# Graph network on one core: the order of work ahead of the first adjacency product

**Trace summary.** How to read it: one execution, slowest core, us unless ns; L and a number is a source line. 1 busy time by engine, 2 the same in 40 slices (tenths; PEclk the granted TensorE clock), 3 DMA queues, 4 the chain that set the end, 5 groups by cost and what they waited for, 6 DMA issues and landing times.

```text
span 1357.6 us, 18656 instructions
## 1 busy us (share of the span) xinstructions
PE 1262.7 (93%) x6096; PEld 813.0 (60%) x6096; DVE 748.7 (55%) x841; ACT 859.9 (63%) x1032; POOL 191.2 (14%) x248
## 2 busy tenths in 40 slices
PE   7899999999999999999998767659999999999996
PEld 6677744444444444444445555426887788888774
DVE  4777710000000010111018999987988988888996
ACT  3566645555555555565558987725777777777773
POOL 0400000000000000000002588860000000000332
PEclk9999999999999999999999888879999999999998
DMA  8578500000000100000005100148998889999993
GB/s 284 189 277 293 200 1 0 1 0 1 0 1 0 48 1 8 9 8 9 0 9 211 30 23 23 28 127 289 323 321 311 303 313 323 340 338 316 310 322 118
DMA packets 57825, 193.84 MB, mean 143 GB/s; under 512 B 7344, under 2 KB 11184, under 8 KB 57456
## 3 DMA queue, kind: packets, MB, share of 16 engines
q1 hardware_dynamic: 53776, 184.51, 38.9%
q0 software_dynamic: 2704, 6.03, 1.5%
q10 hardware_dynamic: 1296, 2.62, 0.5%
HBM read 189.99 MB, written 3.15 MB: 142 GB/s over the span
## 4 chain that ended last, share of the span: by engine, by line
PE 76%; DVE 9%; POOL 7%; issue 3%; DMA 3%; ACT 1%; SPq 0%; POOLq 0%; DVEq 0%; ACTq 0%
PE ps L802 19%; PE ps L795 16%; PE ps L695 10%; PE ps L693 10%; PE ps L694 10%; DVE top_i L1283 3%; DVE top_v L1281 3%; POOL gather L375 3%; DMA raw_cheb<-in_adj_t 2%; POOL plane_x L395 1%; POOL exp_stage L390 1%; PE ps L710 1%; DVE lo_cheb L1042 1%; PE ps L843 1%; PE ps L811 1%
## 5 line engine op out<-in xcount | busy, mean ns | idle before, releaser
L516 ACT ACTIVATE probs<-ps 128x1024 f32<-128x1024 f32 x288 | 273.0, 1029 | 209.4 <-PE ps L795 209.4
L1042 DVE TENSOR_TENSOR lo_cheb<-raw_cheb,hi_cheb 128x1024 fp32r<-128x1024 f32 x253 | 308.0, 1242 | 39.4 <-ACT hi_cheb L425 34.1
L425 ACT ACTIVATE hi_cheb<-raw_cheb 128x1024 fp32r<-128x1024 f32 x253 | 266.2, 1059 | 100.1 <-PE ps L695 67.5
L802 PE MATMUL ps<-probs,v_rows 128*64 128x512 f32 x1152 | 265.7, 600 | 0.0
L802 PEld LDWEIGHTS ps<-probs,v_rows 128*64 128x64 f32 x1152 | 75.2, 136 | 150.8 <-issue 118.3
L795 PE MATMUL ps<-q_hi,k_hi 64*128 64x512 f32 x576 | 125.3, 432 | 1.5 <-DVE q_lo L1042 1.5
L693 PE MATMUL ps<-hi_cheb,a_hi 128*128 128x512 f32 x288 | 118.1, 410 | 0.0
L795 PE MATMUL ps<-q_lo,k_hi 64*128 64x512 f32 x576 | 113.8, 392 | 0.0
L795 PE MATMUL ps<-q_hi,k_lo 64*128 64x512 f32 x576 | 113.3, 390 | 0.0
L695 PE MATMUL ps<-hi_cheb,a_lo 128*128 128x512 f32 x288 | 112.6, 391 | 0.0
L694 PE MATMUL ps<-lo_cheb,a_hi 128*128 128x512 f32 x288 | 112.4, 390 | 0.0
(11 more groups left out here) (160 smaller groups left out, 1792.8 us busy)
## 6 DMA issues: line engine op xcount, KB each, us to landing
raw_cheb<-in_adj_t SPq DMA_DIRECT2D x264, 512.0 KB, 5.3
raw_front<-in_adj_t SPq DMA_DIRECT2D x72, 512.0 KB, 4.8
adj_kept<-in_adj_t SPq DMA_DIRECT2D x6, 512.0 KB, 9.7
plane_x<-in_x_cols SPq DMA_DIRECT2D x6, 256.0 KB, 5.4
xh<-in_x_rows SPq DMA_DIRECT2D x1, 1536.0 KB, 10.7
plane_x<-in_x_rows ACTq DMA_DIRECT2D x1, 1536.0 KB, 7.6
y_scratch<-y_rows SPq DMA_DIRECT2D x6, 256.0 KB, 2.7
out_rows<-out_stage POOLq DMA_DIRECT2D x5, 256.0 KB, 4.4
```

What stands on the lines that cost most here:

```text
L425: return act.activation(dst, src, ACT.Copy)
L516: act.activation(probs[g % PROBS], ps[:, HEADS * s * TW:HEADS * (s + 1) * TW], ACT.Tanh).then_inc(tanh_done, 1)
L802: mm = pe.matmul(bank(6)[h * DH:(h + 1) * DH, :], v_rows[b][:, g * P + h * DH:g * P + (h + 1) * DH], probs[g % PROBS][:, h * TW:(h + 1) * TW],
L1042: return dve.tensor_tensor(out=dst, in0=a, in1=b.bitcast(F32), op=ALU.subtract)
```

**Starting point.**

| | us |
|---|---|
| median of 3 runs | 1357.88 (1355.95 to 1359.34) |
| the profiled execution's own time | 1359.25 |
| its span in the trace | 1357.6 |
| TensorE matmuls busy | 1262.7 (93%) |
| ScalarE busy | 859.9 (63%) |
| VectorE busy | 748.7 (55%) |
| GpSimd busy | 191.2 (14%) |

**Reference program.**

```python
# x: 3072 x 128, adj: 3072 x 3072, all f32
corr = x @ x.T
corr = corr / jnp.linalg.norm(corr, axis=1, keepdims=True)
h0, h1, h2 = jnp.split(x @ w_h.T, 3, axis=-1)
f0, f1 = jnp.split((adj + corr) @ h0 @ w_hf.T, 2, axis=-1)
y = h2 + relu(f0 + h1) * f1
# then: two attention layers (tanh scores), the three nearest rows by cosine, a layer norm,
# two Chebyshev convolutions with adj (two products with adj each), a layer norm
```

**Modification.** x's rows are loaded first, in six pieces with a semaphore each, and x's columns after them. x^T x is accumulated in 128 columns (without h0) as the pieces come in, and x^T h0 is formed as (x^T x) w0, one 128 x 128 product. h0, and x times both, run tile by tile, two tiles of h0 ahead; ScalarE and VectorE follow tile by tile, with the first splits of adj between them. GpSimd takes the inverse norms in two halves of three tiles. The other weights are loaded by ScalarE's queue one after each of the chunks 4 to 11 of the first tile, and TensorE waits for them after that tile. The gate's products stand ahead of chunk 3, not 2.

```diff
@@ -128,7 +127,7 @@
         k_lo = [at(f"k_lo{b}", 36 * b + 12, N, F32R) for b in range(LAYERS)]
         v_rows = [at(f"v_rows{b}", 36 * b + 24, N) for b in range(LAYERS)]
-        xh = cols(at("xh", 36, 2 * N)[:, :], 2 * P)
+        x_rows_s, corr = at("x_rows_s", 36, N), at("corr", 48, N)
         raws_front = [at(f"raw_front{i}", 60 + 4 * i, CW) for i in range(RAWS)]
         hi_front = [at(f"hi_front{i}", 84 + 4 * i, CW, F32R) for i in range(SPLITS)]
         lo_front = [at(f"lo_front{i}", 100 + 4 * i, CW, F32R) for i in range(SPLITS)]
...
@@ -284,10 +287,11 @@
                     sp.wait_ge(lo_kept, split_no(n_pass, t, c) + 1)
                 fetch(n_pass, t, c, adj_in[c % RAWS])
+            for t in range(TILES):
+                sp.dma_start(x_rows_s[:, t * TW:(t + 1) * TW], x_rows_d[:, t * TW:(t + 1) * TW]).then_inc(rows_in[t], 16)
             sp.dma_start(wh_s[:, :], w_h).then_inc(loaded_first, 16)
             for t in range(TILES):
                 sp.dma_start(plane_x[:, t * TW:(t + 1) * TW], x_cols_d[:, t * TW:(t + 1) * TW]).then_inc(x_in[t], 16)
-            sp.dma_start(xh[:, :, 0:P], cols(x_rows_d)).then_inc(rows_in, 16)
             for n_pass in range(1 + 2 * LAYERS):
                 if n_pass == 1:
                     with sp.Fori(0, TILES) as t:
...
@@ -331,15 +335,17 @@
             pool.wait_ge(consts_set, 1)
-            pool.wait_ge(uc_summed, BLOCKS // 2)
-            inv_root(inv_norm[:, :], squares[:, :], BLOCKS).then_inc(norm_kept, 1)
-            pool.wait_ge(norm_kept, 1)
-            pool.wait_ge(uc_kept, BLOCKS // 2)
-            for t in range(TILES):
-                part = xh[:, BPT * t:BPT * (t + 1), P:2 * P]
-                scale = inv_norm[:, BPT * t:BPT * (t + 1)].unsqueeze(2).to_broadcast([P, BPT, P])
-                pool.tensor_tensor(out=part, in0=part, in1=scale, op=ALU.mult).then_inc(corr_scaled, 1)
+            for half in range(2):
+                pool.wait_ge(uc_summed, TILES // 2 * (half + 1))
+                some = slice(BLOCKS // 2 * half, BLOCKS // 2 * (half + 1))
+                inv_root(inv_norm[:, some], squares[:, some], BLOCKS // 2).then_inc(norm_kept, 1)
+                pool.wait_ge(norm_kept, half + 1)
+                pool.wait_ge(uc_kept, TILES // 2 * (half + 1))
+                for t in range(TILES // 2 * half, TILES // 2 * (half + 1)):
+                    part = cols(corr[:, t * TW:(t + 1) * TW])
+                    scale = inv_norm[:, BPT * t:BPT * (t + 1)].unsqueeze(2).to_broadcast([P, BPT, P])
+                    pool.tensor_tensor(out=part, in0=part, in1=scale, op=ALU.mult).then_inc(corr_scaled, 1)
             with pool.Fori(0, TILES) as t:
...
@@ -435,23 +441,29 @@
                 copy(his[c % SPLITS][:, :], raw_chunk(n_pass, t, c)).then_inc(hi_kept, 1)
+            def h0_hi_of(g):
+                act.wait_ge(h0_ready, g + 1)
+                copy(h0_hi[:, g * TW:(g + 1) * TW], h0_bank(g)).then_inc(h0_split, 1)
+            def gram_of(k):
+                act.wait_ge(gram_ready, k + 1)
+                copy(gram[:, k * P:(k + 1) * P], bank(6 + k)[:, 0:P]).then_inc(gram_kept, 1)
+            def corr_of(g):
+                act.wait_ge(uc_squared, g + 1)
+                copy(cols(corr[:, g * TW:(g + 1) * TW]), uc_blocks(g)[:, :, P:2 * P]).then_inc(uc_kept, 1)
+            gram_of(0)
+            h0_hi_of(0)
+            gram_of(1)
+            h0_hi_of(1)
             for g in range(TILES):
-                act.wait_ge(h0_ready, g + 1)
-                copy(h0_hi[:, g * TW:(g + 1) * TW], bank(g)).then_inc(h0_split, 1)
-            for dst, src in ((whf_s, w_hf), (wq_s, wq), (wk_s, wk), (wv_s, wv), (ffn_s, ffn_w), (ffnb_s, ffn_b),
-                             (cheb_s, cheb_w), (chebb_s, cheb_b)):
-                act.dma_start(dst[:, :], src).then_inc(loaded, 16)
-            for c in range(SPLITS):
-                high_part(0, 0, c, hi_front)
-            act.wait_ge(gram_ready, 1)
-            copy(gram[:, :], bank(6)[:, 0:2 * P]).then_inc(gram_kept, 1)
-            for i in range(BLOCKS // 2):
-                act.wait_ge(uc_squared, i + 1)
-                copy(xh[:, 2 * i:2 * i + 2, P:2 * P], cols(bank(uc_bank(i)), 2 * P)[:, :, P:2 * P]).then_inc(
-                    uc_kept, 1)
+                if g + 2 < TILES:
+                    h0_hi_of(g + 2)
+                corr_of(g)
+                if g >= 2:
+                    high_part(0, 0, g - 2, hi_front)
             def gate_relu_of(tau):
                 act.wait_ge(gate_ready, 2 * tau + CREDIT + 1)
...
@@ -468,9 +480,13 @@
                 act.wait_ge(kv_ready, 2 * tau + CREDIT + 2)
                 copy(v_rows[0][:, tile(tau)], ps[:, tile(tau)]).then_inc(v0_kept, 1)
+            weights = ((whf_s, w_hf), (wq_s, wq), (wk_s, wk), (wv_s, wv), (ffn_s, ffn_w), (ffnb_s, ffn_b),
+                       (cheb_s, cheb_w), (chebb_s, cheb_b))
             for c in range(CHUNKS):
                 if c >= SPLITS:
                     high_part(0, 0, c, hi_front)
+                    dst, src = weights[c - SPLITS]
+                    act.dma_start(dst[:, :], src).then_inc(loaded, 16)
                 for i in range(TILES):
                     if c == min(9 + i, CHUNKS - 1):
                         act.wait_ge(corr_turned, i + 1)
...
@@ -711,32 +727,42 @@
                 return mm
-            pe.wait_ge(loaded_first, 16)
             for j in range(BLOCKS):
                 if j % BPT == 0:
-                    pe.wait_ge(x_in[j // BPT], 16)
-                mm = pe.matmul(ps[:, j * P:(j + 1) * P], plane_x[:, j * P:(j + 1) * P], wh_s[:, 0:P],
-                               start=True, stop=True)
-                if j % BPT == BPT - 1:
-                    mm.then_inc(h0_ready, 1)
-            pe.wait_ge(rows_in, 16)
-            for j in range(BLOCKS):
-                if j % BPT == 0:
-                    pe.wait_ge(h0_kept, j // BPT + 1)
-                mm = pe.matmul(bank(6)[:, 0:2 * P], xh[:, j, 0:P], xh[:, j, :], start=(j == 0), stop=(j == BLOCKS - 1))
+                    pe.wait_ge(rows_in[j // BPT], 16)
+                rows = x_rows_s[:, j * P:(j + 1) * P]
+                mm = pe.matmul(bank(6)[:, 0:P], rows, rows, start=(j == 0), stop=(j == BLOCKS - 1))
             mm.then_inc(gram_ready, 1)
-            pe.wait_ge(gram_kept, 1)
-            for i in range(BLOCKS // 2):
-                if i >= UC_BANKS:
-                    pe.wait_ge(uc_kept, i - UC_BANKS + 1)
-                for k in range(2):
-                    j = 2 * i + k
-                    mm = pe.matmul(bank(uc_bank(i))[:, k * 2 * P:(k + 1) * 2 * P], plane_x[:, j * P:(j + 1) * P], gram[:, :],
+            def h0_of(g):
+                pe.wait_ge(x_in[g], 16)
+                if g >= 2:
+                    pe.wait_ge(h0_kept, g - 1)
+                for q in range(BPT):
+                    j = BPT * g + q
+                    mm = pe.matmul(h0_bank(g)[:, q * P:(q + 1) * P], plane_x[:, j * P:(j + 1) * P], wh_s[:, 0:P],
+                                   start=True, stop=True)
+                mm.then_inc(h0_ready, 1)
+            def uc_of(g):
+                if g >= 2:
+                    pe.wait_ge(uc_kept, g - 1)
+                for q in range(BPT):
+                    j = BPT * g + q
+                    mm = pe.matmul(uc_blocks(g)[:, q, :], plane_x[:, j * P:(j + 1) * P], gram[:, :],
                                    start=True, stop=True)
                 mm.then_inc(uc_ready, 1)
+            pe.wait_ge(loaded_first, 16)
+            h0_of(0)
+            pe.wait_ge(gram_kept, 1)
+            pe.matmul(bank(7)[:, 0:P], gram[:, 0:P], wh_s[:, 0:P], start=True, stop=True).then_inc(gram_ready, 1)
+            h0_of(1)
+            pe.wait_ge(gram_kept, 2)
+            for g in range(TILES):
+                if g + 2 < TILES:
+                    h0_of(g + 2)
+                uc_of(g)
             def gate_of(tau):
...
@@ -761,22 +787,23 @@
                 mm.then_inc(kv_ready, 1)
             front = (h0_hi, h0_lo, hi_front, lo_front)
-            pe.wait_ge(loaded, 16 * 8)
+            pe.wait_ge(h0_kept, TILES)
             pe.wait_ge(ident_set, 2)
             for c in range(CHUNKS):
                 i = c - 5
                 if 0 <= i < TILES:
-                    pe.wait_ge(uc_kept, BLOCKS // 2)
+                    pe.wait_ge(uc_kept, TILES)
                     pe.wait_ge(corr_scaled, i + 1)
                     for q in range(BPT):
-                        mm = pe.transpose(bank(2 + i)[:, q * P:(q + 1) * P], xh[:, BPT * i + q, P:2 * P], ident[:, :])
+                        mm = pe.transpose(bank(2 + i)[:, q * P:(q + 1) * P], corr[:, (BPT * i + q) * P:(BPT * i + q + 1) * P], ident[:, :])
                     mm.then_inc(corr_turned, 1)
                 adj_chunk(0, 0, c, *front)
             pe.wait_ge(corr_kept, TILES)
+            pe.wait_ge(loaded, 16 * 8)
             with pe.Fori(1, TILES) as t:
                 for c in range(CHUNKS):
-                    if c == 2:
```

(45 more changed lines are left out.)

**Predicted.** TensorE was taken as the limit, behind a serial chain before the first chunk; the second tile 10 to 11 us earlier plus most of 2.6 us at the gate gave about 12.5 us: 1345.3 us, 1340 to 1351 in 8 of 10.

**Effect.** Faster: a run takes 0.92% less time than it did.

The changed kernel took 1345.57 us (median of 4 runs, 1343.31 to 1346.85) against 1357.81 us of the kernel before on the same chip: ratio 0.9908, 95% interval 0.9893 to 0.9923, or about 12.2 us less. The profiled execution took 1345.22 us, with a span of 1343.5 us.

A forecast was written before the change was run, and what follows sets the result against it.

The forecast's parts named there:

- The gram (x^T x) starts when the first rows land, about 4.5 us, and ends at 11.5: Front: x^T x starts at about 4.5 us instead of 14.94; half the columns, about 6 us, stretched by a slow start.
- slow and bound by arrival: Start of x^T x: first eight 128-column products took 2.04 us against 5.26 for the next forty, so the end is 11.5.
- The front ends near 29.5 us, 9 earlier: After the gram: h0 about 6 us, small product with copies 1.2, products with the gram 10.6; some 9 us earlier.
- The first tile takes 20 to 21 us: First tile, 22 us before: minus 2.1 for scaled rows, plus some 3 for low parts; second tile starts near 50.
- other waits shrink: First tile: unnamed further waits get shorter, no size given, leading to the estimate of 20 to 21 us.
- The later gate takes away most of the 2.6 us of waits: Tiles with a gate: the later gate removes most of the 2.6 us that TensorE waits for VectorE's sum.
- What is saved reaches the end: Later stages depend on TensorE's chain alone, so the saving should reach the end, together about 12.5 us.
- The way to be slower: First tile: loaded VectorE delays every chunk, TensorE stays slow; costs the 12 us and 5 more, about 1363; slower 0.03.

**Why the prediction was right in its total, and where its terms were off.**

The forecast was 1345.3 us, between 1340 and 1351; the median is 1345.57. The main cause of the outcome is the shorter chain ahead of the first chunk, and in it the order of the loads. With the gate (the first small products of the tile before, formed between the chunks of the next tile) put back at its old place, the new front alone took 1348.32 us, 0.9934 of the kernel before, about 9 of the 12 us. With only the loads of x's rows put back behind its columns, 5.5 us of the gain were lost by the medians (6.2 by the ratios), and the first chunk started at 34.97 us instead of 29.11 (37.94 before). So of the 8.8 us ahead of the first chunk 5.9 are due to the load order and 3.0 to the rest of the new front, which no run takes apart. The moved gate is the second cause: alone in the kernel before it brought 4.6 us, of which the trace puts 3.9 in the tiles with a gate, and putting it back cost 2.8 us by the medians (3.5 by the ratios).

Step by step:

- *The gram (x^T x) starts when the first rows land, about 4.5 us, and ends at 11.5.* It started at 3.63 and ended at 12.18. The end was near by luck: it took 8.55 us, not 7, and began 0.9 us earlier. The forecast called the start slow and bound by arrival. It was slow, but not bound by arrival: all rows lay in place at 8.4 us, with more than half of the instructions still to start, and with the rows loaded last the same 48 instructions took 8.48 us. TensorE's own slow start sets the pace, one instruction every 0.21 us for the first 6 us and then one every 0.11.
- *The front ends near 29.5 us, 9 earlier.* Right: the products with the gram ended at 29.47 us, and the first chunk started at 29.11 us against 37.94, 8.8 us earlier.
- *The first tile takes 20 to 21 us.* This step failed: it took 23.5 us, from 29.11 to 52.61, and the second tile came 7.6 us earlier, not 10 to 11. The forecast took 2.1 us off for the scaled rows, put some 3 us on for the low parts, and then took more off because "other waits shrink". In the kernel before there was hardly another wait to shrink: this tile took 22.3 us, with 2.1 of waiting for the scaled rows and 0.33 ahead of the next tile, so 19.9 us of products. The changed kernel has the same work, 20.1 us, plus 0.95 and 0.79 us for low parts and 1.61 us for a load that the forecast didn't see: the change moved the weights into the first tile, and TensorE waits for all eight ahead of the second. The size of that wait is in part chance. The last load took 7.8 us to land in this execution and 6.7 to 7.2 in three others of the new front; in two of those TensorE waited 0.76 and 0.87 us for it. With the wait moved to the gate the second tile started at 51.05 us, but the load had landed at 50.8 there.
- *The later gate takes away most of the 2.6 us of waits.* Too small. In the two traces 3.9 us came off between the second tile's start and the last h2 product. A later tile shortened from 22.24 to 21.59 us, by 0.65, where its recorded wait is only 0.4. The wait is counted from the modelled end of the product before it, and in a stream without a stop the next product starts before that end: the gate's first product started 0.79 us behind the start of the last chunk product (85.74 to 86.53 us), and 0.23 behind it in the changed kernel (78.20 to 78.43). That is 0.56 us, and the gate's first product, two instructions, took 0.1 us longer behind the stop (0.95 against 0.85 us to the start of the next), which makes up the 0.65.
- *What is saved reaches the end.* Right: the first cosine product, 700 us into the run, came 12.4 us earlier.

So the front, the largest term, held, and the rest of the total was luck: some 3 us too many in the first tile met 2 us too few at the gate. The remaining microsecond came by the clock where attention starts. Between the first score and the first product with tanh's output the trace before has 5.9 us and the one after 4.8, behind the same two waits, 0.85 us for VectorE's sum and 1.48 for the low part of q. Windows there, in the kernel before and then in the changed one (columns: length, busy time and count of PE, PEld, DVE, ACT, POOL, then the granted clock, DMA share, GB/s):

```profile
175.30:178.60 3.30, 2.76 (x14) 2.21 (x16) 0.48 (x1) 1.02 (x1) 0.00 (x0) 0.50 0.00 0
...
164.30:169.10 4.80, 4.79 (x36) 3.09 (x36) 0.00 (x0) 3.78 (x5) 0.00 (x0) 1.00 0.00 0
```

The kernel before ran at 1.2 GHz here (0.50), the changed one at 2.4 (1.00). The kernel before with only the gate moved has 1.00 and 4.8 us there too; the changed kernel has a fall when its columns are loaded first and when its wait for the weights is moved (5.9 us each), and a longer one when its gate is put back (7.2 us). So these runs don't show it to be an effect of the change, and it moved single spans by 1.1 to 2.4 us.

The way to be slower, with VectorE holding up every chunk of the first tile, came in a small form only: two waits of 1.74 us together. GpSimd's scaling did slow VectorE: the low part ahead of the first of these waits took 1.74 us, and three later ones 2.06 us each while GpSimd was scaling, against a median of 1.22; but by then VectorE was ahead of TensorE, which didn't wait for those three. GpSimd's second three tiles took 6.07 us beside a busy VectorE against 4.02 for the first three. The Trainium skill, "SBUF — State Buffer", section "SBUF: two separate sides", says that a VectorE instruction with two SBUF inputs and a GpSimd instruction that reads SBUF contend for a shared pair of ports, which the one that starts first holds for its whole length while the other waits. The trace agrees that both get longer; it can't show the lock itself.

**What to carry to other kernels.**

Ahead of a stream that fills TensorE, look for the load whose product everything else waits on, and give it the first place in the queue, before data that only later products need. Wait for late loads where they are used and not at the nearest loop boundary (here the trace shows a wait of 0.8 to 1.6 us at such a boundary, and the runs no gain in time from moving it); and where a wait's recorded releaser had long been done, look for another wait in the program at the same place. A forecast should count each wait that it removes by its row: "other waits shrink" had no row, and was the term that failed.

**What the runs showed of the hardware.**

- TensorE was slow at its first products, with x's rows first (from 3.63 us) and with its columns first (from 9.55): one instruction every 0.21 us and later one every 0.11, with weight loads of 333 ns (median) and later 192. The windows print a granted clock of 1.00 for this start, but the trace's record of the clock has no entry yet there. Its first entry, 1.00 (2.4 GHz), stands at 9.79 us and at 15.57, and the pace doubles at the same places (between 9.77 and 9.89, and at 15.6). That the start ran at 1.2 GHz is inferred from this; where the record does show that level, from 14.9 to 18.2 us in the kernel before, the products of x's rows also took twice the time. The start isn't of one length: with only the gate put back, the pace of the same front doubled at 8.6 us, and its first chunk came at 28.57. The Trainium skill, "TensorE: Matmul & The Clock Gate", Part 1, says that the throttled clock is the default and that activity releases it. The durations here agree.
- A load of 1 KB on ScalarE's queue took 7.8 us from issue to landing while SyncE's queue moved chunks of 512 KB and the DMA share from 40 to 50 us was 1.00. The Trainium skill, "DMA: Bandwidth & Descriptors", section "Issuing engines are not separate DMA queues", says that loads from any engine run on the same 16 DMA engines and interleave. The trace fits that. It can't tell how much of the 7.8 us was waiting behind the 384 KB load issued before it on ScalarE's own queue (at 42.45 us, 5.8 us to land) and how much was sharing with SyncE's chunks.
- At the start of attention the granted clock behind the same two short waits (0.85 and 1.48 us) stayed at 1.00 in two of six profiled executions and fell in the other four; in the lowest stretch of 4 us it was 0.50 (all of it at 1.2 GHz).
